# Reordering the transfers of the stacks and clears, and moving elementwise work from VectorE to GpSimd (POOL), in a transformer block with routed experts

## The edit

The tables move the stacks of sequence 1 and delay all maxima by two steps; the first 7 weight parts are spaced 6 steps apart from step 6 on, not 8 from step -5 on; the loads and splits of the late weights ("settle") go to step 2. Six clears are issued early, not nine, and the rest from step -2 on by ACT's queue. The second set of fixed rows goes behind the first stack. For sequence 0, ACT's queue issues the second half of the stack. POOL takes over: the normalisation and the k half of the rotation for sequences 1 to 3, all residual additions of attention, and all low halves of the 16 weight parts.

```diff
-                "stack0": -25, "stack1": -20}
-MAXIMA = -13
-MAXIMA_AT = {"m_turn0": -5, "m_turn1": 5}
+FRONT_SECOND = {... "qk_turn1": -24, "stack0": -24, "stack1": -23}
+MAXIMA = -11
+MAXIMA_AT = {"m_turn0": -3, "m_turn1": 5}
-SETTLE = FRONT_FIRST["stack1"] + 6
+SETTLE = 2
-EARLY_CLEAR = 9
-CLEAR_AT = range(0, 2 * (PADS - EARLY_CLEAR), 2)
+EARLY_CLEAR = 6
+CLEAR_AT = range(-2, 2 * (PADS - EARLY_CLEAR) - 2, 2)
 def part_at(n):
-    return -5 + 8 * n if n < EARLY_W else STEPS * B + 1 + 2 * (n - EARLY_W)
+    return 6 + 6 * n if n < EARLY_W else STEPS * B + 1 + 2 * (n - EARLY_W)
...
 # sync
             for n in range(EARLY_CLEAR):
                 clear(sp, n)
-            fixed_rows(1)
...
                     if name == "stack0":
-                        stack(b, 0)
-                    if name == "stack1":
-                        stack(b, 1)
+                        stack(sp, b, 0)
+                        if b == 0:
+                            late_loads()
+                            fixed_rows(1)
+                            sp.wait_ge(S["mod_ready"], 2)
+                            sp.dma_start(mods[:, :], mod4[:, :]).then_inc(S["mods_stored"], 16)
+                    if name == "stack1" and b:
+                        stack(sp, b, 1)
...
 # gpsimd
+                    if (stage, name) == ("front", "norm") and b:
+                        pool.wait_ge(S["t_full"], T_TURN["front", "h_turn", b - 1] + 1)
+                        pool.wait_ge(S["ln1_rstd"], b + 1)
+                        for t in range(TILES):
+                            last = G.tensor_scalar(xn[:, 0, t, :], x_sb[:, TILES * b + t, :], mv[:, 0, t, 0:1],
+                                                   rstd[:, 0, t:t + 1], ALU.subtract, ALU.mult)
+                        last.then_inc(S["ln1_xn"], 1)
...
                         G.tensor_tensor(ra[:, 0:C], ra[:, 0:C], rb[:, 0:C], ALU.add).then_inc(S["rope_added"], 1)
+                        if b:
+                            G.tensor_tensor(ra[:, C:], ra[:, C:], rb[:, C:], ALU.add).then_inc(S["rope_added"], 1)
+                    if name in ("proj0", "proj1"):
+                        i = TILES * b + int(name[-1])
+                        pool.wait_ge(S["a_free"], A_TURN[stage, name, b] + 1)
+                        G.tensor_tensor(x_sb[:, i, :], x_sb[:, i, :], delta[:, :], ALU.add).then_inc(S["x1_ready"], 1)
+                    if name == "part":
+                        pool.wait_ge(S["part_hi"], b + 1)
+                        _, raw, (hi, lo) = part_views(b)
+                        G.tensor_tensor(lo, raw, hi.bitcast(F32), ALU.subtract).then_inc(S["part_ready"], 1)
...
 # scalar
                         if key == ("front", "qk_turn1", 0):
+                            stack(act, 0, 1)
...
 # vector: the same four operations are taken out
-                        dve.wait_ge(S["a_free"], A_TURN[key] + 1)
-                        VE.tensor_tensor(x_sb[:, i, :], x_sb[:, i, :], delta[:, :], ALU.add).then_inc(S["x1_ready"], 1)
...
-                    if name == "part":
-                        dve.wait_ge(S["part_hi"], b + 1)
-                        _, raw, (hi, lo) = part_views(b)
-                        low(lo, raw, hi).then_inc(S["part_ready"], 1)
```

More of the change, by code:

```diff
@@ L65 @@
                "stack0": -20, "stack1": -19}
-FRONT_SECOND = {"stats": -39, "norm": -36, "h_turn": -35, "qkv0": -31, "qk_turn0": -28, "qkv1": -27, "qk_turn1": -26,
-                "stack0": -25, "stack1": -20}
-MAXIMA = -13
-MAXIMA_AT = {"m_turn0": -5, "m_turn1": 5}
+FRONT_SECOND = {"stats": -39, "norm": -36, "h_turn": -35, "qkv0": -31, "qk_turn0": -28, "qkv1": -27, "qk_turn1": -24,
+                "stack0": -24, "stack1": -23}
+MAXIMA = -11
+MAXIMA_AT = {"m_turn0": -3, "m_turn1": 5}
 BACK_AT = {"y_out0": 10, "y_out1": 18, "spread": 18, "y_turn0": 19, "n_turn0": 22, "y_turn1": 23, "proj0": 24,
@@ L377, in clear, with stack @@
                             padrow.unsqueeze(1).to_broadcast([P, tiles, ROW])).then_inc(S["xs_clear"], 16)
+        def stack(queue, b, c):
+            queue.wait_ge(S["t_free"], T_TURN["front", "qk_turn1", b] + 1)
+            if b >= 2:
+                queue.wait_ge(S["st_full"], HEADS * (b - 2) + PAIRS * (c + 1))
+            for j, which, order in ((c, 0, Q_STACK), (2 + c, 1, K_STACK)):
+                for s, part in enumerate(order):
+                    queue.dma_start(unit(which, b, c)[D * s:D * (s + 1), :].bitcast(F32),
+                                    qk_p[part][:, j * T:(j + 1) * T].bitcast(F32)).then_inc(stack_sem[b % 2][c], 16)
         block = ctx.enter_context(nc.Block())
@@ L415, in late_loads @@
                 sp.dma_start(wproj_raw, wproj.rearrange("(k p) n -> p k n", p=P)).then_inc(S["ld_proj"], 16)
-                sp.wait_ge(S["mod_ready"], 2)
-                sp.dma_start(mods[:, :], mod4[:, :]).then_inc(S["mods_stored"], 16)
             def load_part(n):
@@ L426, in load_part @@
                 sp.dma_start(dst, src).then_inc(S[f"ld_part{n % 2}"], 16)
[L428 to L437, removed]
             for step in STEPS_ALL:
@@ L441, in _ @@
                     if name == "stack0":
-                        stack(b, 0)
-                    if name == "stack1":
-                        stack(b, 1)
+                        stack(sp, b, 0)
[6 more added lines that the diff above has]
+                        stack(sp, b, 1)
                     if name == "settle":
                         load_part(0)
-                    if (stage, name, b) == ("front", "stack1", 0):
-                        late_loads()
                     if name in ("m_turn0", "m_turn1"):
@@ L711, in stats, with normalise @@
                 VE.bn_aggr(mv[:, ln, 1, :], st6[:, ln, 1, :]).then_inc(S[f"ln{ln + 1}_var"], 1)
-            def normalise(ln, b):
-                dve.wait_ge(S[f"ln{ln + 1}_rstd"], b + 1)
+            def normalise(b):
+                dve.wait_ge(S["ln1_rstd"], b + 1)
                 for t in range(TILES):
-                    last = VE.tensor_scalar(xn[:, ln, t, :], x_sb[:, TILES * b + t, :], mv[:, ln, t, 0:1],
-                                            rstd[:, ln, t:t + 1], ALU.subtract, ALU.mult)
-                last.then_inc(S[f"ln{ln + 1}_xn"], 1)
+                    last = VE.tensor_scalar(xn[:, 0, t, :], x_sb[:, TILES * b + t, :], mv[:, 0, t, 0:1],
+                                            rstd[:, 0, t:t + 1], ALU.subtract, ALU.mult)
+                last.then_inc(S["ln1_xn"], 1)
             def modulate(b):
@@ L865, in _ @@
                     if (stage, name) == ("front", "norm"):
-                        if b:
-                            dve.wait_ge(S["t_full"], T_TURN["front", "h_turn", b - 1] + 1)
-                        normalise(0, b)
                         if b == 0:
+                            normalise(0)
                             first_weights()
@@ L903, in _ @@
                           .then_inc(S["a_free"], 1)
-                        dve.wait_ge(S["a_free"], A_TURN[key] + 1)
-                        VE.tensor_tensor(ra[:, C:], ra[:, C:], rb[:, C:], ALU.add).then_inc(S["rope_added"], 1)
+                        if b == 0:
+                            dve.wait_ge(S["a_free"], A_TURN[key] + 1)
+                            VE.tensor_tensor(ra[:, C:], ra[:, C:], rb[:, C:], ALU.add).then_inc(S["rope_added"], 1)
                     if name in ("qk_turn0", "qk_turn1"):
```

## What the kernel has to compute

```python
mod = (_silu(L0_c) @ L0_wmod).reshape(4, 6, 1, -1)      # sa, ca, ga, sb, cb, gb
h = _layernorm(x) * (1 + ca) + sa
x = x + ga * attention(h)     # 16 heads of 16, rotary q and k, causal softmax, projection
h = _layernorm(x) * (1 + cb) + sb
x = x + gb * ffn(h)           # 8 routed experts (top 2 of softmax scores), hidden 176,
                              # and one shared expert of hidden 352
```

## Where the time went without the edit

| | before |
|---|---|
| median of 3 runs | 314.56 us (313.83 to 314.81) |
| the profiled execution | 316.44 us, span 314.6 us |
| TensorE busy | 234.9 us (75%) |
| VectorE (DVE) busy | 193.3 us (61%) |
| ScalarE (ACT) busy | 114.7 us (36%) |
| POOL busy | 68.9 us (22%) |
| chain that ended last, by engine | PE 46%, DVE 18%, SPq 15%, DMA 8%, issue 6%, ACT 4%, POOL 1% |

### Profiler output for the unedited kernel

The page is one execution under the profiler, slowest core; times in us unless marked ns, Lnnn a source line. Parts: engine busy times, 40 slices in busy tenths (PEclk is TensorE's granted clock), DMA queues, the critical chain, the costliest instruction groups (busy, mean ns, idle before and its releaser), DMA issues.

```text
span 314.6 us, 5527 instructions
## 1 busy us (share of the span) xinstructions
PE 234.9 (75%) x1709; PEld 191.9 (61%) x1709; DVE 193.3 (61%) x565; ACT 114.7 (36%) x283; POOL 68.9 (22%) x88
## 2 busy tenths in 40 slices
PE   5979108559799489976988685498697999999800
PEld 2643105249587377855676473488696899999700
DVE  3484400764657367867676453687776877776346
ACT  1212000113235323534355253345554456565400
POOL 2030100101011101110510320017240244444563
PEclk9599756955779879979899797599689999999965
DMA  6999898199626990079322122214136233340083
GB/s 217 286 240 334 163 122 104 47 156 169 223 87 200 141 163 0 23 106 117 127 79 88 27 92 60 74 57 119 60 98 160 57 103 120 110 132 32 2 274 126
DMA packets 31227, 38.51 MB, mean 122 GB/s; under 512 B 4169, under 2 KB 26058, under 8 KB 31200
## 3 DMA queue, kind: packets, MB, share of 16 engines
q1 hardware_dynamic: 25488, 30.07, 45.9%
q10 hardware_dynamic: 3840, 3.86, 3.9%
q0 software_dynamic: 1872, 4.23, 3.9%
HBM read 16.60 MB, written 14.86 MB: 100 GB/s over the span
## 4 chain that ended last, share of the span: by engine, by line
PE 46%; DVE 18%; SPq 15%; DMA 8%; issue 6%; ACT 4%; POOL 1%; ACTq 0%; DVEq 0%; POOLq 0%
PE ST L1053 10%; SPq L376 5%; PE Y L1053 4%; SPq L403 4%; PE A L1053 4%; SPq L436 4%; PE Y L1110 3%; PE SQ L1096 3%; DMA wstage<-in_wproj 3%; PE ST L1075 2%; PE TB L1053 2%; DVE rowmax L857 2%; PE ST L1022 2%; PE SQ L1235 2%; PE BB L1053 2%
## 5 line engine op out<-in xcount | busy, mean ns | idle before, releaser
L857 DVE TENSOR_REDUCE rowmax<-SQ 128x2 f32<-128x256 f32 (+1 forms) x64 | 34.7, 552 | 37.5 <-PE SQ L1096 37.2
L594 ACT ACTIVATE PR<-ST 128x384 f32<-128x384 f32 x64 | 31.0, 490 | 40.5 <-PE ST L1075 39.9
L1092 PE MATMUL SQ<-mask_b,ident_b 128*128 128x256 bf16 x64 | 21.0, 329 | 24.6 <-DMA arena_lo<-qk_lo 20.6
L1096 PE MATMUL SQ<-arena_lo,arena_hi 65*128 65x256 f32 (+1 forms) x128 | 33.7, 354 | 0.0
L1075 PE MATMUL ST<-arena_hi,arena_lo 67*128 67x256 f32 (+1 forms) x128 | 30.2, 321 | 0.0
L554 POOL DMA_INDIRECT ys<-V,target x23 | 22.4, 974 | 26.6 <-DVE target L1005 22.6
L529 POOL TENSOR_TENSOR ra<-ra,rb 128x256 f32<-128x256 f32 x8 | 7.8, 969 | 85.1 <-DVE rb L902 85.1
L1096 PEld LDWEIGHTS SQ<-arena_lo,arena_hi 65*128 65x128 f32 x128 | 24.8, 240 | 0.1
L517 POOL DMA_INDIRECT xs<-rows,slot x16 | 16.6, 1036 | 37.9 <-DVE slot L824 34.1
L1075 PEld LDWEIGHTS ST<-arena_hi,arena_lo 67*128 67x128 f32 x128 | 22.5, 220 | 1.4
L1092 PEld LDWEIGHTS SQ<-mask_b,ident_b 128*128 128x128 bf16 x64 | 7.0, 110 | 26.4 <-DMA arena_lo<-qk_lo 21.1
(11 more groups left out here) (234 smaller groups left out, 662.3 us busy)
## 6 DMA issues: line engine op xcount, KB each, us to landing
wstage<-in_w SPq DMA_DIRECT2D x14, 352.0 KB
xs<-gb_bc SPq DMA_DIRECT2D x9, 520.0 KB, 8.6
xs<-gb_bc ACTq DMA_DIRECT2D x7, 520.0 KB, 4.2
PR<-xs SPq DMA_DIRECT2D x19, 130.0 KB, 2.1
arena_hi<-qk_hi SPq DMA_DIRECT2D x16, 128.0 KB, 5.2
arena_lo<-qk_hi SPq DMA_DIRECT2D x16, 128.0 KB, 6.2
spread<-mods SPq DMA_DIRECT2D x4, 384.0 KB
wstage<-in_wmod SPq DMA_DIRECT2D x1, 1024.0 KB, 6.6
```

The lines of the kernel that those rows point to most:

```text
L594: nc.scalar.activation(PR[:, n % PSLOTS, :], ST[n % 2][:, 0:3 * P], ACT.Exp, scale=D ** -0.5)\
L857: VE.tensor_reduce(rowmax[:, t, col:col + 2], src, AX.X, ALU.max).then_inc(S["sq_free"], 1)
L1092: M(bk[:, :, t * P:(t + 1) * P], ident_b[:, :], mask_b[:, :].unsqueeze(1).to_broadcast([P, 2, P]), start=True, stop=False, skip_group_chec ...
L1096: last = M(bk[:, e, 0:(t + 1) * P], unit(0, b, c)[0:Q_ROWS, at + t * P:at + (t + 1) * P], unit(1, b, c)[0:Q_ROWS, at:at + (t + 1) * P], st ...
```

## On the chip

Run time went up by 7.4%.

The kernel became slower. The changed kernel took 337.6 us (median of 4 runs, 336.55 to 340.92) beside 314.69 us for the kernel before on the same chip: a ratio of 1.0742, 95% interval 1.0652 to 1.0831. The forecast of 308 us, range 301 to 315, missed in direction and size. Some executions, of the kernel before too, took over 1.5% more than the fastest of their kernel, and the ratios leave those out.

A forecast was written before the change was run, and what follows sets the result against it. The kernel was taken as bound, where the change acts first, by transfers building sequence 0's stacked queries and keys. Terms: 7.5 + 1.5 + 1 saved, 2.5 + 1 paid, about 6.5 us: 308 us, 8 times in 10 between 301 and 315.

The forecast's parts named there:

- The first stack: Sequence 0's stacked queries and keys: issue can start 11.5 us earlier, of which 7 to 8 us counted as won.
- Starting the maxima two steps later gives it room: Middle of the kernel: delayed maxima give room to a later stack's 6.6 us transfer holding TensorE; 1 to 2 us won.
- VectorE relieved: VectorE loses about 24 us of work to POOL, most of it not on the path; 1 us won.
- Late weights and residuals on POOL: Late weights' buffer cycle: slower low halves cost 2 to 3 us; the last sequence's residual additions about 1 us more.
- The strongest way to a slower kernel: POOL, working in order, holds scatters behind slow low halves, feeding staging buffers late: about 318 us; chance of slower 0.14.

## Review

### Why the prediction was wrong

The main cause is the order of transfers on the sync queue. The turn of the first half of the row maxima was moved from step -5 to -3, counted from the first score of their sequence. Sequence 0's maxima then come after both halves of sequence 1's stack (at -8 and -7 on the same count). The maxima of sequences 1 and 2 now come one step after the first half of the next sequence's stack, where they had come one step ahead of it. The queue issues in program order, so two small transfers of maxima, which gate the first score, wait while 12 or 6 stack transfers of about 0.6 us each are issued, and then share the DMA engines with them. TensorE idles 11.9, 10.8 and 7.3 us ahead of the first scores of sequences 0, 1 and 2, where the kernel before had issued the maxima as soon as they were ready and waited at most 1.9 us. With these step tables alone put back, and all the rest of the change kept, the kernel took 314.74 us, 0.9987 of before (0.9940 to 1.0033), against 337.6 us with them. With the tables kept and only the transfers of maxima moved to ScalarE's queue it took 321.53 us. The same tables on the kernel before cost 39 us (355.92 beside 316.50).

The three waits do not weigh the same. The first one takes up the gain at the first stack: the first exponential comes 0.9 us earlier than before. The other two, 18.1 us less the 4.6 us of a wait that went, make up 13.5 of the 22.2 us lost during attention. In another 7.6 us TensorE was busy longer for nearly the same matmuls, at a lower granted clock (0.78 in sequence 1's stretch, 0.90 before).

- **The first stack, 7 to 8 us won.** Right in the changed kernel up to the maxima: the first maximum ran at 40.23 us, not 48.40, and the turn of the maxima 8.2 us earlier. The gain then went into the new wait: the first exponential came only 0.9 us earlier. As time saved, the term was too large all the same. In four other kernels that issue the first stack in the same way the first maximum waited for it until 41.7 to 42.8 us. With the old tables put back it waited until 45.0, the first exponential came 2.6 us earlier than before, and the kernel was no faster than before (0.9987). So even without the failed step below, the forecast saving of 6.5 us was not there. Why the gain at the first stack shrinks was not isolated.
- **"Starting the maxima two steps later gives it room", 1 to 2 us won.** This is the step that failed. It looked only at what the delay gives the stack ahead of the maxima, not at what comes behind them: the turn of the maxima moved with them, past the stack pieces in the sync queue's order. The 4.6 us that TensorE waited for sequence 2's stack are gone, but waits of 10.8 and 7.3 us stand in their place. With the maxima's steps alone put back the kernel took 320.37 us (1.0081 of before); of the three waits only sequence 0's was left (12.4 us), and the one for sequence 2's stack was back (5.5 us); with the stacks' steps alone put back it took 337.23 us (1.0588) and kept all three.
- **VectorE relieved, 1 us won.** Nothing of this is seen in the time. With all four moves to POOL undone the kernel took 337.0 us (mean of two runs), 1.070 times before, and 1.0742 times with them. VectorE's busy time fell by 12.7 us and not by the 24 us of the work moved, in part because small instructions on it then lasted as long as POOL's operations beside them.
- **Late weights and residuals on POOL, 2.5 + 1 us lost.** About right in sum: from the last exponential to the end 130.0 us with the moves, 126.7 without them, 126.8 before. Its parts were not right: the low halves took 1.69 us for 704 columns and 2.39 us for 1024, where the estimates were 2.5 and 3.5, and about 1.5 us of the loss is a VectorE instruction that waited for POOL's low half, which the prediction does not have. The Trainium skill, "GPSIMD Engine Reference", section on elementwise cycle accounting, has an addition of two inputs and 2,048 columns 1.96 times slower there than on VectorE. The trace agrees for these subtractions, 1.89 us against 0.98 in the mean (1.92 times).
- **The strongest way to a slower kernel** was put on POOL's order of work. It was in-order waiting that did it, but on the sync queue, and the time it gave, 318 us, was 20 us short.

What stays open: how much of TensorE's longer busy time in attention the waits themselves caused, and why the kernel with the maxima on ScalarE's queue still waited 8.9 us ahead of its first score; that the stack transfers under way were the reason is argued, not isolated.

### What to carry to other kernels

When steps in a schedule are moved, write down for each queue the order of its transfers before and after, not only the order of the compute. A small transfer that gates the critical engine (here two of 8 KB) must not follow a batch of large ones that nobody waits for yet; check both what a delayed piece waits for and what waits for it. And a wait labelled "issue" can be a wait for a transfer: the semaphores in the code ahead of that line tell which ones it can be.

### What the runs showed of the hardware

- Moving a small transfer to another queue did not free it of the large ones. The maxima issued at 56.54 us from ScalarE's queue, while the sync queue was issuing the stack, were followed by the first score only at 65.64, 9.1 us later; issued between the two halves of a stack on one queue, in the kernel before, they took 4.8 us (66.03 to 70.82). In these 9.1 us the DMA share was 1.16 at 115 GB/s, so the engines were busy throughout; in the changed kernel's wait from 58 to 70 us it was 0.98 at 135 GB/s. The Trainium skill, "DMA: Bandwidth & Descriptors", section "Issuing engines are not separate DMA queues", says that transfers started by different engines run on the same 16 DMA engines and interleave. The delay here agrees with that.
- A wait can leave TensorE at the lower of its two clock levels afterwards. In the changed kernel the granted clock was 1.00 (2.4 GHz) ahead of the second wait and 0.50 (1.2 GHz) behind it, from 112.2 to 116 us, with TensorE busy all the time. It fell during the wait (0.71 over it), in which TensorE did almost nothing. Rows: stretch, its length, busy time of PE, PEld, DVE, ACT and POOL, granted TensorE clock, DMA share, GB/s.

```profile
96.00:101.30 5.30, 4.25 (x46) 3.16 (x44) 2.91 (x6) 3.12 (x7) 2.61 (x3) 1.00 0.57 188
101.30:112.20 10.90, 0.13 (x3) 0.04 (x2) 0.42 (x1) 0.35 (x1) 0.00 (x0) 0.71 1.10 189
112.20:116.00 3.80, 3.80 (x26) 2.94 (x30) 1.12 (x2) 0.98 (x2) 0.00 (x0) 0.50 1.17 133
```

Ahead of the first wait the clock was at the lower level already: 0.50 in the 2 us before it as well as in it.

```profile
56.00:58.00 2.00, 1.79 (x9) 1.37 (x9) 1.24 (x4) 0.36 (x1) 0.00 (x0) 0.50 1.13 125
58.00:70.00 12.00, 0.09 (x2) 0.04 (x2) 0.54 (x2) 0.00 (x0) 0.00 (x0) 0.50 0.98 135
```

- A small VectorE instruction can last until an elementwise operation on POOL ends. In the changed kernel a 1x23 instruction (e_of) took 2.95 us and ended at 252.74, and a low half on POOL ended at 252.70; ntop took 1.82 us and ended at 243.79, a low half on POOL at 243.76. With the moves to POOL undone e_of took 0.17 us and the longest ntop 0.32 us.

```profile
241.97 1.82 DVE L805 TENSOR_SCALAR ntop<-top 128x2 f32<-128x2 f32 x1
242.04 1.72 POOL L547 TENSOR_TENSOR arena_lo<-wstage,arena_hi 128x704 fp32r<-128x704 f32 x1
...
249.79 2.95 DVE L855 TENSOR_SCALAR e_of<-e_f 1x23 int32<-1x23 f32 x1
250.31 2.39 POOL L547 TENSOR_TENSOR arena_lo<-wstage,arena_hi 88x1024 fp32r<-88x1024 f32 x1
```
